# Gathers of 128 rows in place of 125 in the node stage of a two-layer graph network

## The edit

The four gather buffers get 128 partitions. The gathers write all 128, with indices from all 128 partitions of `gidx`; everything that reads the buffers still sees the first 125.

```diff
-        nr = [dense(NPART, DG * GROUP_ROW, GROUP_ROW) for _ in range(4)]
+        nr_all = [dense(P, DG * GROUP_ROW, GROUP_ROW) for _ in range(4)]
+        nr = [ap[0:NPART, :, :] for ap in nr_all]
...
                 for c in range(DG):
                     pool.indirect_dma_start(
-                        out=nr[s][:, c, :], out_offset=None, in_=d_grp[:, :],
-                        in_offset=bass.IndirectOffsetOnAxis(ap=gidx[0:NPART, k * DG + c:k * DG + c + 1], axis=0),
+                        out=nr_all[s][:, c, :], out_offset=None, in_=d_grp[:, :],
+                        in_offset=bass.IndirectOffsetOnAxis(ap=gidx[:, k * DG + c:k * DG + c + 1], axis=0),
                     ).then_inc(D["in"][s], 16)
```

## What the kernel has to compute

```python
# layer 0: messages of the edges, mean over each node's incoming edges
msg = einsum('ei,eio->eo', x[src], (edge_attr @ W_e + b_e).reshape(E, 16, 16))
x = _layernorm(x + segment_mean(msg, dst) + bias)
# layers 1 and 2: per relation, mean of the sources' rows, times a matrix
h = relu(x @ root1 + b1 + sum_r(agg_r(x) @ W1[r]))
y = h @ root2 + b2 + sum_r(agg_r(h) @ W2[r])
out = _layernorm(x + y)
```

## Where the time went without the edit

| what | before |
|---|---|
| median of 3 runs | 2095.39 us (2092.11 to 2097.5) |
| profiled execution: its own time / its span | 2090.01 us / 2088.2 us |
| mean granted TensorE clock, share of full speed | 0.706 |
| busy TensorE / VectorE / ScalarE / GpSimd | 1154.2 / 1305.6 / 872.7 / 1452.2 us |
| node stage (first gather to the end) | 1728.8 to 2088.2 us |
| gathers of the node stage (L686) | 200, busy 249.0 us |
| gathers of the edge stages (L604) | 3 x 392, busy 403.2, 400.7 and 391.4 us |

### One profiled run, no edit

How to read it: one execution, slowest core, us unless ns; L and a number is a source line. 1 busy time by engine, 2 the same in 40 slices (tenths; PEclk the granted TensorE clock), 3 DMA queues, 4 the chain that set the end, 5 groups by cost and what they waited for, 6 DMA issues and landing times.

```text
span 2088.2 us, 17732 instructions
## 1 busy us (share of the span) xinstructions
PE 1154.2 (55%) x4882; PEld 726.7 (35%) x4882; DVE 1305.6 (63%) x2408; ACT 872.7 (42%) x1821; POOL 1452.2 (70%) x1394
## 2 busy tenths in 40 slices
PE   3747767676633554455445155455555431677776
PEld 1313333332313444444444122222222211555555
DVE  5787888878754666656666245555555552566675
ACT  3635767675612434443444244444444410232222
POOL 5777777777417777777776277777777747877770
PEclk9978999999965555555555566666666655788777
DMA  6333444444221344434443312122222123454441
GB/s 194 85 83 84 122 105 125 107 129 107 65 66 26 94 112 112 111 92 100 112 112 89 98 31 39 31 39 39 40 39 40 30 50 92 108 128 120 121 124 52
DMA packets 243233, 180.27 MB, mean 86 GB/s; under 512 B 145172, under 2 KB 221282, under 8 KB 243034
## 3 DMA queue, kind: packets, MB, share of 16 engines
q1 hardware_dynamic: 176786, 139.46, 22.7%
q0 software_dynamic: 63664, 39.59, 12.7%
q10 hardware_dynamic: 2696, 0.23, 0.1%
HBM read 80.38 MB, written 102.37 MB: 88 GB/s over the span
## 4 chain that ended last, share of the span: by engine, by line
POOL 42%; issue 17%; PE 14%; DVE 14%; ACT 9%; DMA 4%; DVEq 0%; SPq 0%; ACTq 0%; POOLq 0%
POOL got L604 19%; POOL scratch L604 19%; PE ps_m L767 5%; ACT sign_out L957 5%; POOL arena L686 4%; PE ps_m L894 3%; ACT rows L985 2%; PE ps_hist L717 2%; DVE arena L1256 2%; DVE scanned L1418 2%; DVE prod_both L1432 2%; DMA arena<-group_sums,gidx 1%; DVE part_sum L1439 1%; PE ps_hist L718 1%; ACT keep L976 1%
## 5 line engine op out<-in xcount | busy, mean ns | idle before, releaser
L604 POOL DMA_INDIRECT x_src<-in_x,src_i x392 | 403.2, 1028 | 144.6 <-issue 126.5
L604 POOL DMA_INDIRECT got<-group_sums,last_of_src x392 | 400.7, 1022 | 126.2 <-issue 124.3
L604 POOL DMA_INDIRECT scratch<-group_sums,last_of_src x392 | 391.4, 999 | 124.7 <-issue 124.1
L767 PE MATMUL ps_m<-w,turned 128*128 128x512 f32 (+1 forms) x616 | 368.0, 711 | 73.6 <-DVE prod_both L1432 50.8
L957 ACT ACTIVATE sign_out<-ps_hist,arena 128x392 f16<-128x392 f32 x392 | 226.7, 583 | 201.7 <-PE ps_hist L718 199.1
L686 POOL DMA_INDIRECT arena<-group_sums,gidx x200 | 249.0, 1245 | 67.0 <-issue 59.2
L1418 DVE TENSOR_TENSOR_SCAN scanned<-keep,group_part 128x240 f32<-128x240 bf16 (+1 forms) x448 | 259.0, 645 | 19.0 <-ACT rows L985 10.7
L812 PE MATMUL ps_turn<-ident,prod_both 128*128 128x128 f32 x224 | 60.9, 428 | 298.6 <-DVE prod_both L1583 298.6
L985 ACT ACTIVATE rows<-scanned 128x952 f32<-128x952 f32 (+2 forms) x84 | 190.6, 2269 | 33.3 <-DVE scanned L1418 33.3
L717 PE MATMUL ps_hist<-key_hi,arena 128*128 128x392 f16 x392 | 134.7, 344 | 98.1 <-ACT sign_out L957 54.0
L757 PE MATMUL ps_turn<-ident,padded 128*128 128x128 f32 x224 | 49.4, 360 | 251.0 <-DVE padded L1651 246.9
(11 more groups left out here) (222 smaller groups left out, 2186.2 us busy)
## 6 DMA issues: line engine op xcount, KB each, us to landing
group_sums<-rows SPq DMA_DIRECT2D x56, 896.0 KB
group_sums<-rows SPq DMA_DIRECT2D x56, 476.0 KB, 4.5
arena<-edge_src SPq DMA_DIRECT2D x28, 896.0 KB, 4.4
group_sums<-rows SPq DMA_DIRECT2D x28, 448.0 KB
x_src<-in_x,src_i POOLq DMA_INDIRECT x392
got<-group_sums,last_of_src POOLq DMA_INDIRECT x392
scratch<-group_sums,last_of_src POOLq DMA_INDIRECT x392
x_src<-in_x SPq DMA_DIRECT2D x20, 280.0 KB
```

Of the source, the lines that this page charges most:

```text
L604: pool.indirect_dma_start(out=to[:, t, :], out_offset=None, in_=table, in_offset=bass.IndirectOffsetOnAxis(ap=of[:, k * K + t:k * K + t + ...
L767: mm = pe.matmul(ps_msg[g % 2][:, cols * t:cols * (t + at_once)], turns[:, g * P:(g + 1) * P], w[:, t:t + at_once, :], start=True, stop=True)
```

## On the chip

The edit saved 0.73% of the run time.

The changed kernel takes 2081.03 us, median of 6 runs (2075.33 to 2084.31), against 2095.36 us (2092.06 to 2097.93) for the kernel before: ratio 0.9927, 95% interval 0.9914 to 0.9940, or 14.3 us less. The profiled execution took 2080.54 us, with a span of 2078.8 us and a mean granted TensorE clock of 0.708.

A forecast was written before the change was run, and what follows sets the result against it. The prediction took GpSimd's gathers and the loop of VectorE, ScalarE and TensorE as nearly level limits of the node stage. Fill, landing and other gather waits gave 18.5 us: 2095.4 - 18.5 = 2077 us, range 2068 to 2096 us.

The forecast's parts named there:

- the largest term: Node stage, VectorE's waits for gathers other than the fill: of 20.7 us in ten places, 15 us expected back.
- the step called weak: Node-stage gathers on GpSimd: 0.25 us blamed on the odd row count, so ten gathers take 12.5 us, not 15.
- The fill: Node stage, VectorE's first wait for gathers, 28.3 us: 2.5 us less, and perhaps 1 us more in landing.
- the two limits are nearly level: Node stage: GpSimd's gathers cost 15.7 us a chunk, and the loop with VectorE is almost as long.
- After that the loop of VectorE, ScalarE and TensorE sets the pace: Node stage, once the waits are recovered: the remaining 30 us or more saved on GpSimd are worth nothing.
- The way to the other side: Node-stage gathers cost by rows and bytes: 0.03 us more on each of 200, 6 us, 2101 us; slower had chance 0.09.

## Review

### Why the prediction was right in the total and wrong in where the gain would come from

The main cause of the 14.3 us: a gather of 128 rows occupies GpSimd for 0.946 us at the median, one of 125 rows for 1.200 us (starts 1.25 against 1.50 us apart), and while the node stage fills its pipeline GpSimd's ten gathers set the pace. With 128 rows in the first six of twenty chunks alone the kernel took 2080.4 us, the same as with the change everywhere (2081.0 us); in the last fourteen alone, 2091.5 us. With GpSimd's spacing of 1.50 us put back by a filler, a short memset behind each gather, and the gathers left at 128 rows, it took 2089.1 us, and 8 to 10 of the 14.3 us were gone. In the traces VectorE's waits for gathers, from the first gather to its start on the seventh chunk, fell from 46.4 to 35.0 us. (Below, a period is the time from VectorE's start on one chunk to its start on the next: the fill is followed by nineteen periods.)

The forecast was 2077 us, a gain of 18.5 us, and the measured one was 14.3 us. That it came so near has some luck in it: the largest term was too large, and a wait that the sum did not have made up for part of it.

- *The 0.25 us between a gather of 125 rows and one of 128 is the price of the odd row count and not of the 1,040-byte rows, the step called weak.* It held as to rows against bytes. With 1,040-byte rows throughout, going from 125 to 128 rows took the median from 1.200 to 0.946 us, and 125 rows of 104 bytes still took 1.19 us. Oddness is not what makes a count dear: 124 rows 1.287 us, 125 rows 1.19 us, but 120 rows 0.974 and 64 rows 0.899 us. The Trainium skill (DMA: Bandwidth & Descriptors, Why a DMA increments its semaphore by 16 and not by 1) says that a transfer uses the largest number of engines up to 16 that divides its row count. By that rule 128, 112, 96 and 64 rows go to 16 engines, 120 to 15, 125 to 5 and 124 to 4. The packets in the traces agree: of a gather of 125 rows 30 carry four rows and 5 carry one, as five shares of 25 rows give, and of one of 128 rows 32 carry four, as sixteen shares of 8 give. The holds go with the rows per engine: for 4, 6, 7, 8, 25 and 31 rows (8 is that of 128 rows in the changed kernel) they are 0.899, 0.925, 0.949, 0.946, 1.19 and 1.287 us, about 0.014 us for each further row of one engine; 120 rows, 8 on each of 15, took 0.974 us, 0.03 us more than 128. The landing was 2.8 us for 128 rows and 3.9 us for 125, but 3.7 us for 120 rows issued right behind 124, so rows per engine alone do not set it. Why GpSimd is held longer when fewer engines share the rows was not tested.

- *"The fill gives 2.5 us, and perhaps 1 us more in landing."* Right: the first chunk came 17.8 us behind the first gather, and after the change 14.2 us.

- *Of the 20.7 us of other waits for gathers, 15 us come back.* This step was too large. VectorE's waits for gathers beside the first went from 20.7 to 10.6 us, 10.1 us back, and only 7.5 us of that in the first six periods. The other 2.5 us lay in the last thirteen and bought nothing there, as VectorE then waited 62.6 in place of 60.1 us for TensorE. The first six periods together gave 11.5 us: the 7.5 us, and 3.8 us by which VectorE waited less for TensorE's sums (19.8 to 16.0 us), a term that the forecast did not have. TensorE's granted clock was higher in the fourth and fifth period than before (0.96 and 0.75 against 0.86 and 0.70); whether that gave the 3.8 us was not tested. In the first two periods VectorE still waits 5.7 and 4.2 us, as its own work on the first chunks is short (chunks come 12.5 us apart, which is ten gathers at 1.25 us): there GpSimd still is the limit, only a faster one. The sum by parts is 3.6 + 11.5 + 0.1 + 1.3 = 16.4 us in the traced node stage, and 14.3 us by medians, against the 18.5 us forecast.

- *A chunk costs 15.7 us on GpSimd, the loop of VectorE, ScalarE and TensorE is almost as long, and the two limits are nearly level, as averages over the whole stage.* The average hid two regimes. The last thirteen periods took 205.3 us before and 205.2 us after, so this pair of traces shows no gain there; with 128 rows in the last fourteen chunks alone the kernel gained 3.3 us (1.3 to 8.2). In the first six that loop is faster than GpSimd, as not all parts of VectorE's and TensorE's work have joined it yet: with half of the gathers left out the first two periods took 6.7 and 8.2 us. What was forecast as spread over ten waits lay in the first of them: the second and third chunk alone waited 8.8 and 7.1 us of the 20.7.

- *After that the loop of VectorE, ScalarE and TensorE sets the pace, and the rest saved on GpSimd is worth nothing.* Right in the main. GpSimd's wait for free buffers rose from 5.1 to 29.6 us. With half of the gathers left out it rose to 121.1 us, and eleven of the last thirteen periods stayed between 15.0 and 16.7 us; two fell to 13.5 us, and the thirteen together took 3.3 us less.

- *The way to the other side, a cost by rows and bytes (2101 us).* It did not occur: a gather of 64 rows held GpSimd for 95% of the time of one of 128 rows.

Open: 4.6 us (2.1 to 6.5) of gain remained with GpSimd's spacing put back. 1.4 us of it is the earlier first landing; whether the rest is the lighter load on the DMA engines or a more favourable phase between the loops was not separated. It is about the size of the 3.3 us that 128 rows in the last fourteen chunks alone bring.

### What to carry to other kernels

Give a gather a row count that spreads over all DMA engines, padding with rows that nobody reads: here a gather of 128 rows cost 0.25 us less to issue than one of 125. Before you price such a saving, list the start of every round of the stage and its wait, not the stage's mean: two limits that look level on average may take turns, and only the rounds in which the changed engine is waited for pay. When a filler is used to put a cost back, read its spacing in the trace, since part of it may hide in a pause that was there already.

### What the runs showed of the hardware that was not expected

The late periods are shortest where TensorE's granted clock is highest. Three periods in a row of the changed kernel, then three in a row and one of the short periods of the run with half of the gathers (the columns are length, busy TensorE, weight loads, VectorE, ScalarE and GpSimd, granted clock, DMA share, GB/s):

```profile
1848.58:1863.55 14.97, 10.19 (x55) 7.88 (x53) 10.65 (x17) 4.37 (x9) 10.83 (x11) 0.88 0.49 132
1863.55:1879.71 16.16, 13.11 (x56) 10.05 (x56) 10.66 (x18) 4.37 (x9) 10.84 (x11) 0.69 0.45 122
1879.71:1896.16 16.45, 11.66 (x55) 8.73 (x54) 10.64 (x17) 4.37 (x9) 10.82 (x11) 0.79 0.44 120
```

```profile
1814.64:1831.02 16.38, 11.60 (x56) 8.76 (x55) 10.66 (x18) 4.37 (x9) 6.11 (x6) 0.79 0.30 80
1831.02:1846.04 15.02, 10.24 (x54) 7.93 (x54) 10.64 (x18) 4.37 (x9) 6.09 (x6) 0.88 0.32 87
1846.04:1862.28 16.24, 13.09 (x56) 10.01 (x56) 10.65 (x18) 4.37 (x9) 6.10 (x6) 0.69 0.30 80
1941.59:1955.12 13.53, 10.39 (x56) 8.34 (x55) 10.60 (x17) 4.37 (x9) 6.10 (x6) 0.88 0.35 96
```

At a granted clock of 0.88, mostly the upper level of 2.4 GHz, TensorE is busy 10.2 us and the period is 15.0 us. At 0.69 and 0.79, with more of the time at 1.2 GHz, it is busy 13.1 and 11.6 us and the period is 16.2 and 16.5 us. The pattern is the same with ten gathers per chunk and with five. The order is not strict, as 0.79 has the longest periods, and which of the two drives the other was not tested. The short periods of 13.5 us are not explained by it: their clock is 0.88 too.

Gathers are stretched beside VectorE. Part of the timeline of the changed kernel:

```profile
1909.38 0.86 DVE L1738 SCALAR_TENSOR_TENSOR rel<-x_src,prod_both 125x640 f32<-125x640 f32 x1
1909.38 0.94 POOL L687 DMA_INDIRECT arena<-group_sums,gidx  x1 [0.30 <-issue]
...
1910.50 0.81 DVE L1744 TENSOR_TENSOR rel<-x_src 125x640 f32<-125x640 f32 x1
1910.63 1.50 POOL L687 DMA_INDIRECT arena<-group_sums,gidx  x1 [0.30 <-issue]
1911.23 0.81 DVE L1694 TENSOR_TENSOR x_src<-x_src,arena 125x640 f32<-125x640 f32 x1
...
1912.08 0.82 DVE L1696 TENSOR_TENSOR x_src<-x_src,bias_row 125x640 f32<-125x640 f32 x1
1912.43 1.29 POOL L687 DMA_INDIRECT arena<-group_sums,gidx  x1 [0.30 <-issue]
...
1916.72 0.81 DVE L1720 TENSOR_REDUCE x_src<-prod_both 125x40 f32<-125x640 f32 x1
...
1916.99 0.95 POOL L687 DMA_INDIRECT arena<-group_sums,gidx  x1 [0.30 <-issue]
```

Beside a float32 multiplication and two additions with both inputs in SBUF these gathers take 1.50 and 1.29 us, beside a reduction 0.95 us. Over the 200 gathers the mean is 1.053 us against a median of 0.946 us, 21 us in all; before the change it was 9 us (mean 1.245 us against a median of 1.200). The Trainium skill (SBUF — State Buffer, Who interferes with whom) says that a VectorE instruction with two inputs from SBUF contends with a GpSimd instruction that reads SBUF, and that one with at most one such input, outside the modes that use both ports, does not. The trace agrees in one direction: of the 104 gathers that no VectorE instruction with two SBUF inputs overlapped, none took over 1.0 us. Of the 96 that one overlapped, 48 took over 1.0 us and 48 did not, as the gather at 1909.38, which took 0.94 us with 0.86 us of such an instruction beside it. What decides between them is open. This was read from the timeline and not tested. In the last thirteen periods it costs little, as GpSimd has slack there (27.3 us of waits for buffers).
